# Residual as token rows in an audio tower of two layers: norms fused into their neighbours, and a rounded first expert product

## What was changed

- `h_rows` (128 rows x 24 tiles x 192) takes the place of `hT`. The embedding takes pieces of x as the stationary operand and the weights as the moving one, so that rows come out. One product of 384 columns (rounded x times both parts of W) and one of 192 (the remainder of x times rounded W) stand for three; the bias is a row of the weights. Both attentions write rows: the first by exchanging the operands of its projection, the second by six transposes for each group.
- The four `layernorm` blocks are gone. Mean and variance come from `bn_stats` and `bn_aggr` on VectorE, inside the embedding, the routing, and a new gather with norm. The channel maxima for the first attention are taken in the embedding.
- The experts' first product becomes three rounded ones of a split x and a split w1; the split of w1 is made at the start of the loop's block. The bias b2 is added by VectorE when it takes the result out of PSUM.
- The semaphores are cleared by GpSimd during the first experts' loop and no longer in a block of their own.

```diff
 def build(nc, inp, out):
-        t.hT = [sb("hT0", [CA, TOK]), sb("hT1", [CB, TOK])]
+        t.h_rows = sb("h_rows", [128, RT, C])
         t.embed()
-        t.layernorm("norm1")
         t.attention0()
-        t.layernorm("norm2")
-        t.experts("ffn0", [...], TILES0, last=False)
-        t.clear_semaphores()
         with ExitStack() as scope:
             loaded = t.attention1_loads(scope)
-            t.layernorm("norm3", load_next=loaded[0])
+            t.experts("ffn0", [...], TILES0, last=False, loaded=loaded)
             t.attention1(loaded)
-        t.layernorm("norm4")
         t.experts("ffn1", [...], TILES1, last=True)

 def embed(self):
-                        parts = ((wT_high, low[s]), (wT_low, high[s]), (wT_high, high[s]))
-                        for n, (w, x) in enumerate(parts):
-                            for k in range(2):
-                                cols, rows = seg(k)
-                                for p in range(PATCH):
-                                    mm = pe.matmul(psY[s][k][0:rows, 0:GT], w[:, p, cols], x[:, p, :, :],
-                                                   start=(n == 0 and p == 0), stop=(n == 2 and p == PATCH - 1))
+                def product(j):
+                    pe.wait_ge(low_made, PER * (j // Q3) + 2 + j % Q3)
+                    if j >= 2:
+                        pe.wait_ge(y_kept, j - 1)
+                    for p in range(PATCH):
+                        whole = lambda: pe.matmul(psY[j % 2][0:r, 0:2 * C], high[s][:, p, at:at + r], wT[:, p, :, :],
+                                                  start=(p == 0), stop=(p == PATCH - 1))
+                        rest = lambda: pe.matmul(psY[j % 2][0:r, 0:C], low[s][:, p, at:at + r], wT[:, p, 0, :],
+                                                 start=False, stop=False)
...
+                for j in range(RT):
+                    product(j)
+                    if j >= 2:
+                        turn(j - 2)
...
+                for j in range(RT + 4):                       # VectorE
+                    if j < RT:
+                        for c in chunks_at(j):
+                            lower(c)                          # remainder of x, 4 pieces a group
+                    if 1 <= j <= RT:
+                        measure(j - 1)                        # add the halves into h_rows, bn_stats
+                    if 2 <= j <= RT + 1:
+                        invert(j - 2)
+                    if 1 <= j <= RT:
+                        aggregate(j - 1)                      # bn_aggr
+                    if 4 <= j:
+                        top(j - 4)                            # channel maxima
...
+                for j in range(RT + 3):                       # ScalarE
+                    if 1 <= j <= RT:
+                        spill(j - 1)                          # second half of psY to h_rows
+                    if j < RT:
+                        for c in chunks_at(j):
+                            round_(c)
+                    if 1 <= j <= RT:
+                        root(j - 1)
+                    if 3 <= j:
+                        keep(j - 3)                           # turned rows to xT

 def attention0(self):
-                        for k in range(2):
-                            r = CA + k
-                            mm = pe.matmul(ring[s][0:CA, 0, 0:GT], wT[k][0:r, 3, CA * m:CA * m + CA], oT[0:r, k, :],
-                                           start=(k == 0), stop=(k == 1))
+                        for q in ((0, 1), (2,))[m]:
+                            for k in range(2):
+                                r = CA + k
+                                mm = pe.matmul(ring[s][0:ROWS[q], 0, C * (q % 2):C * (q % 2) + C],
+                                               oT[0:r, k, 128 * q:128 * q + ROWS[q]], wT[k][0:r, 3, :],
+                                               start=(k == 0), stop=(k == 1))
...
-                for k in range(2):
-                    dve.tensor_reduce(gmax[:, k:k + 1], xT[k][0:CA, :], AX.X, ALU.max, apply_absolute_value=True)\
+                dve.tensor_reduce(gmax[:, :], self.x_top[:, :, :], AX.X, ALU.max).then_inc(maxed, 1)

 def attention1(self, loaded):
+                def turn_outputs(i, before):
...
+                        for q in ((0, 1), (2,))[m]:
+                            for k in range(2):
+                                mm = pe.transpose(ring[m][0:ROWS[q], 0, C * (q % 2) + CA * k:C * (q % 2) + CA * k + CA],
+                                                  oT[:, k, 128 * q:128 * q + ROWS[q]], self.ident[0:CA, 0:CA])

 def route(...):
+                for j in range(RT):                           # GpSimd
+                    pool.wait_ge(inverted, j // Q3 + 1)
+                    pool.tensor_scalar(x_rows[0:r, j, :], h_rows[0:r, j, :], moment[0:r, j, 0:1], inv[0:r, j:j + 1],
+                                       ALU.subtract, ALU.mult).then_inc(normed, 1)
...
+                for j in range(RT):                           # TensorE
+                    turn(j)                                   # 2 transposes of x_rows, after normed
+                    if j >= 2:
+                        scores(j - 2)                         # 2 exact products, after ScalarE has kept the turned tile

 def run_experts(...):
                         for k in range(2):
-                            mm = pe.matmul(psH[s][:, half, 0:F // 2], xt[s][0:r, k, :], w1[k][0:r, ...],
-                                           start=(k == 0), stop=(k == 1))
+                            for n, (x, w) in enumerate(((xt_low, w1_high), (xt_high, w1_low), (xt_high, w1_high))):
+                                mm = pe.matmul(psH[s][:, half, 0:F // 2], x[s][0:r, k, :], w[k][0:r, ...],
+                                               start=(k == 0 and n == 0), stop=(k == 1 and n == 2))
...
-                    pe.matmul(psY[:, s, 0:C], self.ones[0:1, 0:128], b2[...], start=False, stop=True).then_inc(y_done[s], 1)
...
+                for k in range(2):                            # ScalarE, then the like on VectorE for w1_low
+                    for e in range(E):
+                        act.activation(w1_high[k][0:CA + k, e, :], w1[k][0:CA + k, e, :], ACT.Copy).then_inc(w1_rounded, 1)
...
-                    dve.tensor_copy(y[s][:, :], psY[:, s, 0:C]).then_inc(y_kept[s], 1)
+                    e = dve.value_load(expert_of[0:1, bass.ds(n * 2 + s, 1)], min_val=0, max_val=E - 1)
+                    dve.tensor_tensor(y[s][:, :], psY[:, s, 0:C], b2[...][:, bass.ds(e * C, C)], ALU.add).then_inc(y_kept[s], 1)

+    def gather_norm(self, name, pos, sorted_y, load_next):    # after the first experts, in place of gather and norm3
+                for g in range(G):                            # VectorE, a group of three row tiles at a time
+                    dve.wait_ge(ready[g], 16 * Q3)
+                    ... h_rows += got; bn_stats; bn_aggr; reciprocal; shift = -mean * inv
...                                                           # ScalarE: sqrt, normed rows, turned rows to xT; TensorE: transposes
```

More of the change, by code:

```diff
@@ L38 @@
 EPS = 1e-5
-CONSTANTS = 17
+CONSTANTS = 16
 O1, O3 = 8, 4
@@ L58, in __init__ @@
         self.nc, self.inp, self.out = nc, inp, out
-        self.used = []
+        self.closed = []
     def semaphore(self, scope, name):
         handle = scope.enter_context(self.nc.semaphore(name))
-        self.used.append(handle)
+        scope.callback(self.closed.append, handle)
         return handle
[L66 to L73, removed]
     def write_constants(self, pool, made):
@@ L120, in embed @@
     def embed(self):
-        nc, inp, hT = self.nc, self.inp, self.hT
+        nc, inp = self.nc, self.inp
+        h_rows, x_all = self.h_rows, self.x_all
         x_d = inp["x"][:, :, 0:N * PATCH]
-        HB = GB // 2
-        with ExitStack() as ctx:
[L130 to L151, removed]
-            block = ctx.enter_context(nc.Block())
-            half = lambda a: slice(HB * a, HB * a + HB)
-            by_position = lambda a: xs[a][:, :, :].rearrange("c b (n p) -> c p b n", p=PATCH)
@@ L164, in _ @@
[L164 to L168, removed]
+                sp.dma_start(w_nat[:, :, 0:CH * PATCH], inp["L0_tok_W"].rearrange("(h e) f -> e h f", h=2)).then_inc(w_in, 16)
+                sp.wait_ge(w_padded, 1)
+                with nc.allow_non_contiguous_dma(reason="one bias value for each row"):
+                    sp.dma_start(w_nat[:, :, CH * PATCH:CH * PATCH + 1], inp["L0_tok_b"].rearrange("(h e a) -> e h a", h=2, a=1))\
+                      .then_inc(b_in, 16)
@@ L170, in _ @@
+                for c in range(CHUNKS):
+                    if c < RING:
+                        sp.wait_ge(padded, c + 1)
+                    else:
+                        sp.wait_ge(low_made, c - RING + 1)
+                    sp.dma_start(xs[c % RING][0:CH, :, :], x_d[CHUNK * c:CHUNK * c + CHUNK].rearrange("b c t -> c b t"))\
+                      .then_inc(x_in[c % RING], 16)
```

(146 more changed lines are left out.)

598 lines of the change are left out of this document (319 added, 279 removed).

## What the kernel has to compute

```python
h = tok(x, W, b)                                  # (64, 46, 192), from patches of 90*16 = 1440
h = h + attn0(layernorm(h), ...)                  # 12 heads; scales its channels by max |x| over all tokens
h = h + ffn0(layernorm(h), ...)                   # 4 experts, top 1, gelu
h = h + attn1(layernorm(h), ...)                  # 12 heads, mixed by small grouped 1x1 convolutions
h = h + ffn1(layernorm(h), ...)                   # 8 experts, top 2, relu
return h

def layernorm(x): return (x - mean(x)) / sqrt(var(x) + 1e-5)
def expert(x, e): return act(x @ W1[e] + b1[e]) @ W2[e] + b2[e]     # 192 -> 768 -> 192
```

## The kernel as it stood

| | us |
|---|---|
| median of 3 runs | 2068.2 (2066.84 to 2078.72) |
| the profiled execution, its own time | 2068.56 |
| its span | 2066.8 |
| TensorE (PE) busy | 1762.1 (85%) |
| VectorE (DVE) busy | 1025.2 (50%) |
| ScalarE (ACT) busy | 664.7 (32%) |
| GpSimd (POOL) busy | 179.8 (9%) |
| stretch 0 to 182 us, embedding: PE busy | 143.13 |
| stretch 965 to 1535 us, second attention: PE busy, DVE busy | 555.49, 407.25 |
| stretch 1700 to 2018 us, loop of the second experts: PE busy, DVE busy, ACT busy | 317.54, 89.47, 42.17 |

### One profiled run, no edit

How to read it: one execution, slowest core, us unless ns; L and a number is a source line. 1 busy time by engine, 2 the same in 40 slices (tenths; PEclk the granted TensorE clock), 3 DMA queues, 4 the chain that set the end, 5 groups by cost and what they waited for, 6 DMA issues and landing times. The chain is left out here.

```text
span 2066.8 us, 28681 instructions
## 1 busy us (share of the span) xinstructions
PE 1762.1 (85%) x9483; PEld 1213.1 (59%) x9484; DVE 1025.2 (50%) x2020; ACT 664.7 (32%) x920; POOL 179.8 (9%) x239
## 2 busy tenths in 40 slices
PE   4999699999882899577999999999988629999990
PEld 3887465666572577345555555555556617777770
DVE  6664646455441222244767866876785412222223
ACT  5662123222220222021655555565551201111110
POOL 1000000000004000400000000000000071000045
PEclk9998669787665899667999999999996559999995
DMA  5450000000033111100000000000000941111123
GB/s 116 112 123 0 12 1 0 0 0 0 1 85 95 32 33 32 50 11 0 1 1 0 0 0 0 0 0 0 0 0 24 279 159 52 32 32 32 32 73 91
DMA packets 70370, 78.15 MB, mean 38 GB/s; under 512 B 6836, under 2 KB 59767, under 8 KB 70330
## 3 DMA queue, kind: packets, MB, share of 16 engines
q1 hardware_dynamic: 63420, 64.10, 11.6%
q0 software_dynamic: 6912, 13.58, 2.2%
HBM read 47.87 MB, written 29.79 MB: 38 GB/s over the span
## 5 line engine op out<-in xcount | busy, mean ns | idle before, releaser
L928 PE MATMUL a_ps_ring<-a_kmix,a_q_masked 102*92 102x368 f32 x768 | 253.7, 475 | 14.5 <-ACT a_kmix L1015 8.1
L1677 PE MATMUL ffn_ps_hid<-ffn_w,ffn_xt 96*128 (+1 forms) x632 | 224.7, 498 | 0.6 <-issue 0.6
L1727 ACT ACTIVATE ffn_hid<-ffn_ps_hid 128x768 f32<-128x768 f32 x79 | 64.1, 811 | 454.0 <-PE ffn_ps_hid L1677 454.0
L1088 DVE SCALAR_TENSOR_TENSOR a_mid<-a_maps,a_conv_wide,a_mid 92x368 f32<-92x368 f32 x336 | 200.9, 598 | 11.9
L1045 ACT ACTIVATE a_maps<-a_ps_ring 92x736 f32<-92x736 f32 x192 | 149.7, 780 | 118.0 <-PE a_ps_ring L928 118.0
L928 PEld LDWEIGHTS a_ps_ring<-a_kmix,a_q_masked 102*92 102x92 f32 x768 | 116.8, 159 | 118.4 <-issue 32.4
L1694 PE MATMUL ffn_ps_y<-ffn_w,ffn_hidT 128*128 x948 | 167.2, 326 | 2.5 <-DVE ffn_hidT L1739 2.5
L903 PE MATMUL a_ps_ring<-xT,a_kmixT 96*96 (+3 forms) x512 | 164.9, 474 | 0.0
L1677 PEld LDWEIGHTS ffn_ps_hid<-ffn_w,ffn_xt 96*128 96x128 f32 (+1 forms) x632 | 116.8, 195 | 68.4 <-issue 7.2
L1694 PEld LDWEIGHTS ffn_ps_y<-ffn_w,ffn_hidT 128*128 128x128 f32 x948 | 152.2, 190 | 3.5 <-issue 2.9
L1735 DVE COPY ffn_xt<-ffn_ps_x_turned 96x256 f32<-96x256 f32 x79 | 33.2, 421 | 213.0 <-PE ffn_ps_x_turned L1665 213.0
(11 more groups left out here) (237 smaller groups left out, 2578.5 us busy)
## 6 DMA issues: line engine op xcount, KB each, us to landing
x_half<-in_x SPq DMA_DIRECT2D x16, 1035.0 KB, 6.9
ffn_x_tile<-ffn_sorted_x SPq DMA_DIRECT2D x79, 96.0 KB, 1.9
ffn_sorted_y<-ffn_y SPq DMA_DIRECT2D x79, 96.0 KB, 1.7
ffn_sorted_x<-zeros SPq DMA_DIRECT2D x1, 5088.0 KB, 18.6
ffn_sorted_y<-zeros SPq DMA_DIRECT2D x1, 5088.0 KB, 21.1
ffn_w<-in_L_ffn_W SPq DMA_DIRECT2D x2, 2304.0 KB
ffn_w<-in_L_ffn_W SPq DMA_DIRECT2D x8, 576.0 KB
ffn_sorted_x<-zeros SPq DMA_DIRECT2D x1, 2496.0 KB, 10.3
```

What stands on the lines that cost most here:

```text
L928: mm = pe.matmul(ring[job % 2][0:NN, j, 0:O1 * N], qm[:, p // 3, p % 3, b, :], kmix[:, p // 3, b, :, :], start=True, stop=True)
L1088: ins = dve.scalar_tensor_tensor(out=mid[p % 2][:, :, :], in0=m[:, :, o, :], scalar=const(p, W2 + o), in1=mid[p % 2][:, :, :], op0=ALU.mul ...
L1677: mm = pe.matmul(psH[s][:, half, 0:F // 2], xt[s][0:r, k, :], w1[k][0:r, :, :].rearrange("c e f -> c (e f)")[:, bass.ds(e * F + half * (F ...
```

## On the chip

The kernel now needs 4.4% less time.

The changed kernel takes 1977.4 us (1975.5 to 1989.1, 4 runs) against 2068.5 us: a ratio of 0.956 (95% interval 0.951 to 0.961), 91 us faster. The prediction had 241 us; the time lies above its range of 1775 to 1890 us.

The account below looks back on a forecast made before the run. TensorE was taken to set the pace where the change acts; 166 us of norm stages and the other terms, 166 - 10 + 10 + 7 + 15 + 65 - 5 - 10 + 3, made 241 us saved, so 1827; predicted 1825 us, range 1775 to 1890.

Parts of the forecast that it names:

- the term of the embedding: Embedding: eight token groups at 16 instead of 17.5 us and an earlier start save 15 us, beside its norm's removed stage.
- the norm trails the products by a few microseconds: Embedding: the norm's replacement runs under other work; with the gather behind the first experts, about 10 us come back.
- The doubt about the narrow product: Embedding: if 192 rounded columns cost about twice what 368 do, it loses some 65 us and the kernel takes 1890 us.
- forecast to lose 10 us: Second attention: six transposes added to each group on a full TensorE cost 10 us.
- forecast to save 10 us: First attention: dropping the search for channel maxima saves about 7 us, its projection in rows 3 us.
- forecast 91 us shorter: Two routings: norm stages go, statistics feed the scores, a dropped second source wins 10 us, splitting weights costs 5 us.
- The split of w1: Before the expert loops: splitting the weights costs 5 us beyond the scatter that it hides under.
- the second routing's dropped source: Second routing: it loses its second source, counted as 10 us won.
- forecast 65 us shorter: Expert loops: rounded first products and no bias product save 0.8 us a tile after overlap, over 79 tiles.
- dropping the bias product: Expert loops: removing the overlapped bias product gives at least 0.3 us a tile.
- rounding: Expert loops: three rounded products at 0.55 us replace an exact one at 0.71; four save 0.65 us a tile.
- forecast 35 us shorter: Gather behind the first experts: its norm's own stage goes and the replacement trails by a few microseconds.

## Afterwards

### Why the prediction was wrong

The direction was right and the size was not: 241 us were forecast, 91 measured. The main cause of the measured outcome: the two expert loops gave 90 us and the missing norm blocks, net of what replaced them, 92 more (22 + 44 + 26), and 90 us went back in the embedding (+20) and in the two attentions (+18 and +52). The step that failed was that the sum was made from durations at whatever clock and order the old kernel had. Its largest miss, 70 of the 150 us, is the term of the embedding, whose products were priced at full clock and ran at half.

**The embedding was forecast 50 us shorter and became 20 us longer.** The claim was that 384- and 192-column products of a rounded x cost about 14 us a group of tokens, from 0.174 us for 368 columns before. The work estimate was right at full clock: a pair takes 0.29 us, 384 pairs 111 us. But the new products (91 partitions, the narrow and the wide one in turn) ran at 1.2 GHz throughout, 0.53 us a pair. The clock stayed low because of the new shape. With 384 columns in both products, over 91 partitions, the stage lasted to 275 us and the clock never rose; with the same products over 96 partitions it rose after 4.3 us and the stage ended at 213 us, and the kernel went from 2010.8 to 1952.7 us. With 96 partitions alone and the narrow product kept, it rose once for 6.8 us: 1975.2 us, no gain. In these runs it took both; why five rows of zeros matter is not shown. The clock isn't the whole of the 70 us either. With both edits the stage (222 us before, forecast at 172) still ended at about 215: a widened pair took 0.35 us instead of 0.29, 23 us over 384 pairs, and TensorE waited 31.4 us for the rows that GpSimd normed. The claim that the norm trails the products by a few microseconds failed there too.

**The doubt about the narrow product was the wrong doubt.** The prediction feared that 192 rounded columns cost twice what 368 do. Widened to 384 they cost more, not less.

**The second attention was forecast to lose 10 us and lost 52.** Only the six transposes were priced; they took 0.7 us a group. What was left out is where the add to the residual stands in VectorE's order: behind a chain of 4.4 us, with TensorE waiting for the PSUM bank in seven groups, 31 us, and then at the low clock: it fell in or right behind each of these waits, to 0.56 over the 5 us behind one of them. With that add moved ahead of the chain the clock stayed at 1.00, the stretch of these products took 571 us instead of 611 (559 before the change), and the kernel took 1939.9 us, 37 us less. The 12 us that stay are close to the 10 forecast. This is the largest single loss that one run removed.

**The first attention was forecast to save 10 us and lost 18.** Its main part took 338 us at a mean clock of 0.74, against 319 at 0.79: 250 and 252 us of full clock, so the same cycles. The loss is clock, by the rows; why the clock fell there more often was not tried, and stays open. It was 0.73 even after the embedding at a mean clock of 0.91, so it isn't handed down from the stage before.

**Routing with its norm was forecast 91 us shorter and became 48 shorter.** The split of w1 was to cost 5 us beyond the scatter it hides under. It hides under nothing, as its block starts only when the scatter's is done: 7 us ahead of the first loop and 14 ahead of the second. Moved into the scatter's block, it gave 10 us; the rest was taken by GpSimd's slowed scatter. The norm of a row tile now takes GpSimd 1.01 us, 24 of them in each routing, and TensorE waited 16 us in all for them. That share was read, not tried. These two make 32 of the 43 us missed here; the other 11 stay open, and so does whether the second routing's dropped source gave the 10 us counted for it.

**The expert loops were forecast 65 us shorter and became 90 shorter.** Mechanism right, one term mis-sized: dropping the bias product, put at 0.3 us a tile at least, was worth 0.67; rounding, put at 0.65, was worth 0.54. Together they gave 1.21 us a tile at full clock, where 0.8 was forecast after overlap. With the exact product put back the kernel took 2000.6 us.

**The gather with norm** was forecast 35 us shorter and became 44 shorter.

The misses add up: embedding 70, first attention 28, second attention 42, routings 43, less 25 of the loops and 9 of the gather, make 149 us, the distance between forecast and result (150).

### What to carry to other kernels

Read a product's price together with its clock, and after a change of shape ask first whether the new stream still raises the clock: filling 91 partitions up to 96 with zeros and widening a product cost cycles and saved 27 us of one stage, while the widening alone cost 35. Where an engine frees another's buffer, place that step in its order by who waits, not by where the data appear; moving one add won 37 us. A hiding place must be in the same block as what it hides, and on engines that don't hold the hidden one up.

### What the runs showed of the hardware

- Dense rounded products over 91 partitions, 384 columns each at 0.32 us, ran for 250 us at 1.2 GHz; the same over 96 partitions were at 2.4 GHz after 4.3 us. The five added rows are zeros.
- The granted-clock column counts 1.00 ahead of the trace's first clock event, 266.2 us here, while durations say 0.5. A weight load of 128 columns tells them apart: 0.33 us low, 0.19 high.
- An indirect scatter issue by GpSimd took 8.37 us instead of 0.96 while VectorE subtracted between SBUF tiles, sixteen instructions of 0.95 us in a row, and ended 0.8 us after the last. The changed kernel has one such, too, at its second loop's start.
- A bias product with a single stationary row and 192 exact columns cost 0.67 us a tile in the loop's pace, about what an exact product of 384 columns over 96 rows does (0.71).
